# Reordering the end of an attention phase and putting 14 unread matmuls into it

### Which function is being tuned?

```python
h = _L0_tok_ref(L0_tok_log_dt, L0_tok_Lambda, x, 1024)
h = jnp.concatenate([jnp.broadcast_to(cls_tok, (h.shape[0], 1, h.shape[2])), h], axis=1)
h = h + _L0_attn_ref(_layernorm(h, axis=-1), L0_attn_Wqk_w, L0_attn_Wqk_b, L0_attn_Wv_w, L0_attn_Wv_b, L0_attn_Wo_w, L0_attn_Wo_b)
h = h + _L0_ffn_ref(_layernorm(h, axis=-1), L0_ffn_W_org, L0_ffn_lora_down, L0_ffn_lora_up, L0_ffn_lora_keys, L0_ffn_Wq)
h = h + _L1_attn_ref(_layernorm(h, axis=-1), L1_attn_eta)
h = h + _L1_ffn_ref(_layernorm(h, axis=-1), L1_ffn_gamma, L1_ffn_beta, L1_ffn_w1, L1_ffn_b1, L1_ffn_w3, L1_ffn_b3)

# _L0_attn_ref: 8 heads of 16
scores = jnp.einsum('bhqd,bhkd->bhqk', q, k)
attn = jax.nn.softmax(scores, axis=-1) / jnp.asarray(HEAD_DIM ** 0.5, x.dtype)
out = jnp.einsum('bhsl,bhlv->bhsv', attn, v)
return out @ Wo_w.T + Wo_b

# _L0_ffn_ref: a base product, and 8 experts of rank 64 weighted by a router on the mean
base = jnp.einsum('bsi,oi->bso', x, W_org)
q = jnp.einsum('bi,ki->bk', x.mean(axis=1), Wq)
coeffs = jax.nn.softmax(jnp.einsum('bk,ek->be', q, lora_keys) / math.sqrt(K), axis=-1)
delta = jnp.einsum('be,bser,ero->bso', coeffs, jnp.einsum('bsi,eir->bser', x, lora_down), lora_up)
return base + delta * (SCALE * MULTIPLIER)
```

### Which lines change?

Five things are changed. The TensorE list gets 14 `unread` products in four groups (3, 4, 3 and 4): 128 rows by 512 columns of 16 bits, written to a PSUM bank that nobody reads before it is overwritten. The transposes of the first base tile, `org(0)`, move from ahead of the last batch's output product to behind the scales' spread; the class values are cut in 6, 6, 10 and 10 batches where they were cut in 10, 8 and 14, and the mean of batch 29 moves behind the output product. In VectorE's list the class scales and a low half go ahead of the statistics of batch 30. In the last part all three lists bring the router's steps forward and put the expert tiles later. The reading of tile sizes on ScalarE is spread over every second turn of the loop, with one pair of semaphores, `ffn0` and `ffn1`, for all these loads. `Part` only renames semaphores.

```diff
@@ -691,6 +702,8 @@
             aoTh, aoTl = sb2("aoTh", [P, P], F16), sb2("aoTl", [P, P], F16)
             vnew, means = small[:, 256:256 + P + 2 * HEADS], qkv[:, 2, 0:KT]
 
+            def landed(t):
+                return 16 * sum(2 if KT <= i < KT + RT else 1 for i in range(t % 2, t + 1, 2))
             HB = T // HEADS
             late = wpair[:].rearrange("p a j t k -> p (a j t k)").bitcast(F32)
             place = [0]
@@ -747,20 +760,22 @@
                         if b % 2:
                             return
                         t = b // 2
+                        if t > 1:
+                            sp.wait_ge(s[f"ffn{t % 2}"], landed(t - 2))
                         if t < KT:
-                            sp.dma_start(w["raw_org"][:, t, :], dram["org"][t * P:(t + 1) * P, :]).then_inc(s["org"], 16)
+                            sp.dma_start(w["raw_org"][:, t, :], dram["org"][t * P:(t + 1) * P, :]).then_inc(s[f"ffn{t % 2}"], 16)
                         elif t < KT + RT:
                             for kt in (2 * (t - KT), 2 * (t - KT) + 1):
                                 sp.dma_start(w["raw_down"][:, kt, :].rearrange("p (e r) -> p e r", e=EXPERTS),
                                              dram["down"][:, kt * P:(kt + 1) * P, :].rearrange("e p r -> p e r"))\
-                                  .then_inc(s["down"], 16)
+                                  .then_inc(s[f"ffn{t % 2}"], 16)
                         else:
                             j = t - KT - RT
                             if j > 1:
                                 sp.wait_ge(s["x1"], 24 + j)
                             sp.dma_start(w["raw_up"][:, j, :],
                                          dram["up"].rearrange("e r o -> (e r) o")[j * P:(j + 1) * P, :])\
-                              .then_inc(s["up" if j < 2 else "up2"], 16)
+                              .then_inc(s[f"ffn{t % 2}"], 16)
 
                     def bias_rows(b, turn, k):
 
@@ -929,8 +942,6 @@
                         pe.wait_ge(s["xl1l"], b + 1)
                         pe.wait_ge(s["qk"], capped(b + 5))
                         after(pe, s["mean"], b)
-                        if b == B - 3:
-                            pe.wait_ge(cl["pc"], 1)
                         for kt in range(KT):
                             cols = slice(kt * P, (kt + 1) * P)
                             pe.matmul(means[:, kt:kt + 1], xl1h[k % 2][:, cols], ones16[:], start=True, stop=False)
@@ -985,7 +996,8 @@
 
                     def org(kt):
                         if kt == 0:
-                            pe.wait_ge(s["org"], 16 * KT)
+                            pe.wait_ge(s["ffn0"], landed(KT - 2))
+                            pe.wait_ge(s["ffn1"], landed(KT - 1))
                             pe.wait_ge(s["pT"], B)
                         elif kt == 2:
                             pe.wait_ge(cl["aoc"], 2)
@@ -1006,6 +1018,11 @@
                                              skip_group_check=True)
                         if end == B:
                             last.then_inc(cl["oc"], 1)
+
+                    def unread(n):
+                        for _ in range(n):
+                            pe.matmul(big[:, 4:8, :].rearrange("p a b -> p (a b)"), wop[:, 0, 0:P], wop[:, 0, 0:512],
+                                      start=True, stop=True)
 
                     def base(first, end):
                         for kt in range(first, end):
@@ -1033,6 +1050,7 @@
                     at(values_a, B - 1)
                     at(out_b, B - 2)
                     at(values_b, B - 1)
+                    unread(3)
                     pe.wait_ge(cl["z"], 1)
                     for t in range(2):
                         pe.transpose(scores[:, 2 + t, :], z[:, t, 0:P], ident[:])
@@ -1042,18 +1060,22 @@
                     for n in range(3):
                         pe.transpose(class1[0:1, n * P:(n + 1) * P], ctop[:, n:n + 1], ident[:])
                     pe.transpose(class1[0:2 * KT, 3 * P:4 * P], scol[:], ident[:]).then_inc(cl["rows"], 1)
-                    org(0)
+                    unread(4)
                     at(turn_o, B - 1)
-                    class_values(0, 10)
-                    at(mean_x, B - 3)
+                    class_values(0, 6)
+                    unread(3)
                     at(out_bias, B - 1)
                     at(out_a, B - 1)
                     at(out_b, B - 1)
+                    class_values(6, 12)
+                    unread(4)
+                    at(mean_x, B - 3)
                     pe.wait_ge(cl["vec"], 1)
                     pe.matmul(class1[:, 0:4], onesr, vec, start=True, stop=True).then_inc(cl["spread"], 1)
-                    class_values(10, 18)
+                    org(0)
+                    class_values(12, 22)
                     at(mean_x, B - 2)
-                    class_values(18, B)
+                    class_values(22, B)
                     org(1)
                     pe.wait_ge(cl["scale"], 1)
                     pe.wait_ge(cl["aoc"], 1)
@@ -1072,31 +1094,30 @@
                     for kt in range(KT):
                         last = pe.transpose(xlct[:, kt, :], xlc[:, kt * P:(kt + 1) * P], ident[:B, :B])
                     last.then_inc(cl["xlct"], 1)
-                    org(4)
                     pe.wait_ge(cl["meanT"], 1)
                     for kt in range(KT):
                         last = pe.matmul(m8[:, 32:64], w["wrouter"][:, kt, :], meanT[:, kt, :], start=(kt == 0),
                                          stop=(kt == KT - 1))
                     last.then_inc(cl["qr"], 1)
-                    org(5)
+                    org(4)
+                    pe.wait_ge(cl["qrs"], 1)
+                    pe.matmul(m8[:B, 64:64 + EXPERTS], qr, w["keys"], start=True, stop=True).then_inc(cl["sr"], 1)
                     pe.wait_ge(cl["xlcTl"], 1)
                     base(0, 1)
-                    pe.wait_ge(cl["qrs"], 1)
-                    pe.matmul(m8[:B, 64:64 + EXPERTS], qr, w["keys"], start=True, stop=True).then_inc(cl["sr"], 1)
-                    base(1, 2)
-                    org(6)
-                    base(2, 4)
-                    org(7)
-                    base(4, 6)
+                    org(5)
                     pe.wait_ge(cl["er"], 1)
                     pe.transpose(m8[:EXPERTS, 96:96 + B], er, ident[:B, :B]).then_inc(cl["ct"], 1)
-                    base(6, 7)
+                    base(1, 2)
                     pe.wait_ge(cl["cT"], 1)
                     pe.wait_ge(cl["sel"], 2)
                     for j in range(RT):
                         last = pe.matmul(m8[:, 128 + j * B:128 + (j + 1) * B], sel[:, j, :], ccT, start=True, stop=True)
                     last.then_inc(cl["coeft"], 1)
-                    base(7, KT)
+                    base(2, 3)
+                    org(6)
+                    base(3, 4)
+                    org(7)
+                    base(4, KT)
 
                 @block.scalar
                 def _(act):
@@ -1152,17 +1173,14 @@
                             act.activation(q16, raw, ACT.Copy, bias=-MAGIC).then_inc(s["qw"], 1)
 
                     def size(t):
+                        act.wait_ge(s[f"ffn{t % 2}"], landed(t))
                         after(act, s["size"], t)
                         act.activation(junk, w["ffn"][:, 2 + t, :], ACT.Abs, accum_out=topcol[:, t:t + 1]).then_inc(s["size"], 1)
 
                     def sizes(b, turn, k):
 
-                        if b >= KT + 6:
-                            t = b - KT - 6
-                            for first, name, count in ((0, "org", KT), (KT, "down", KT), (KT + RT, "up", 2)):
-                                if t == first:
-                                    act.wait_ge(s[name], 16 * count)
-                            size(t)
+                        if k == 0 and turn < SLOTS - 2:
+                            size(turn)
                     act.activation(wpair[:, 0], w["wqkv"][:, 0:2], ACT.Copy, scale=wscale[:, 0:1]).then_inc(s["whi"], 1)
                     act.activation(wvp[:, 0, :, 0:P], w["wqkv"][:, 2], ACT.Copy, scale=wscale[:, 0:1]).then_inc(s["whi"], 1)
                     act.activation(wop[:, 0], w["wo"], ACT.Copy, scale=wscale[:, 0:1]).then_inc(s["whi"], 1)
@@ -1207,18 +1224,18 @@
                     org(1)
                     rest(2)
                     org(2)
-                    rest(3)
                     org(3)
                     act.wait_ge(cl["xlct"], 1)
                     act.activation(xlcT, xlct, ACT.Copy).then_inc(cl["xlcT"], 1)
                     act.activation(carried["xlcTh"][:], xlct, ACT.Copy, scale=X_SCALE).then_inc(cl["xlcTh"], 1)
+                    rest(3)
                     org(4)
-                    rest(4)
-                    org(5)
-                    rest(5)
                     act.wait_ge(cl["nr"], 1)
                     act.activation(er, sr, ACT.Exp, bias=nr, scale=128.0 ** -0.5, accum_out=esum).then_inc(cl["ee"], 1)
```

(36 more changed lines are left out.)

### What did one profiled run look like?

The page is one execution under the profiler, slowest core; times in us unless marked ns, Lnnn a source line. Parts: engine busy times, 40 slices in busy tenths (PEclk is TensorE's granted clock), DMA queues, the critical chain, the costliest instruction groups (busy, mean ns, idle before and its releaser), DMA issues.

```text
span 1782.4 us, 35761 instructions
## 1 busy us (share of the span) xinstructions
PE 1651.1 (93%) x13931; PEld 1084.2 (61%) x13931; DVE 1435.5 (81%) x3037; ACT 815.0 (46%) x1338; POOL 171.7 (10%) x416
## 2 busy tenths in 40 slices
PE   2488889999999998999999999999999999999986
PEld 1377778888887765555565565555655655556532
DVE  7999779999999773778788787887887878878776
ACT  5699658888988540223323233232232332323321
POOL 1000022222222100000000000000000000000000
PEclk7689979999999769999999999999999999999989
DMA  1163658999988464324324234243242342423311
GB/s 50 36 179 95 140 151 231 246 244 243 256 239 216 143 154 110 74 60 88 92 66 106 65 73 103 59 94 82 65 107 64 79 98 62 109 66 67 89 36 39
DMA packets 349052, 203.83 MB, mean 114 GB/s; under 512 B 299360, under 2 KB 321136, under 8 KB 348944
## 3 DMA queue, kind: packets, MB, share of 16 engines
q1 hardware_dynamic: 348640, 202.25, 46.7%
q10 hardware_dynamic: 304, 0.13, 0.1%
HBM read 59.39 MB, written 71.64 MB: 74 GB/s over the span
## 4 chain that ended last, share of the span: by engine, by line
PE 57%; DVE 3%; issue 0%; DMA 0%; ACT 0%; POOL 0%; DVEq 0%; SPq 0%
PE tw_y L1762 6%; PE tw_y L1761 6%; PE tw_y L1760 6%; PE tw_h L1771 6%; PE tw_h L1839 6%; PE tw_ubank L1748 3%; PE tw_ubank L1750 3%; PE tw_ubank L1749 3%; PE tw_y L1827 3%; PE tw_y L1829 3%; PE tw_y L1828 3%; PE tw_r L1807 1%; PE tw_r L1803 1%; PE tw_r L1805 1%; PE tw_gram L1780 1%; PE tw_r L1804 1%
## 5 line engine op out<-in xcount | busy, mean ns | idle before, releaser
L1963 ACT ACTIVATE tw_q<-tw_yb 128x1024 bf16<-128x1024 f32 x32 | 33.8, 1058 | 430.5 <-DVE tw_yb L1658 430.5
L1990 POOL TENSOR_TENSOR tw_s<-tw_v,tw_mhalf 128x1 f32<-128x1 f32 x32 | 48.6, 1519 | 753.5 <-DVE tw_v L1669 753.5
L1839 PE MATMUL tw_h<-w_quant,tw_q2T 128*128 128x512 bf16 x512 | 118.5, 385 | 0.4 <-DMA tw_q2T<-tw_q 0.4
L1771 PE MATMUL tw_h<-w_quant,tw_qT 128*128 128x512 bf16 x512 | 115.7, 379 | 1.5 <-DVE tw_ob L2048 0.9
L1935 ACT ACTIVATE tw_hb<-tw_hb 128x1024 f32<-128x1024 f32 x32 | 33.8, 1057 | 156.8 <-DVE tw_hb L2082 156.8
L270 PE MATMUL tok_out<-w_ffn,tok_g 128*128 128x256 f32 x192 | 66.5, 432 | 37.4 <-DVE w_ffn L418 20.8
L2126 DVE TENSOR_SCALAR tw_sums<-tw_rrs 1x1 f32 (+1 forms) x32 | 4.5, 142 | 117.9 <-PE tw_ubank L1809 117.9
L1827 PE MATMUL tw_y<-w_ffn,tw_uTh 128*128 128x512 f16 x256 | 97.3, 380 | 0.0
L1760 PE MATMUL tw_y<-w_ffn 128*128 128x512 f16 x256 | 97.0, 379 | 0.0
L1761 PE MATMUL tw_y<-w_ffn 128*128 128x512 f16 x256 | 97.0, 379 | 0.0
L1762 PE MATMUL tw_y<-w_ffn 128*128 128x512 f16 x256 | 97.0, 379 | 0.0
(11 more groups left out here) (588 smaller groups left out, 4920.3 us busy)
## 6 DMA issues: line engine op xcount, KB each, us to landing
x_scratch<-tok_st SPq DMA_DIRECT2D x64, 256.0 KB, 4.3
x_scratch<-w_quant SPq DMA_DIRECT2D x32, 512.0 KB, 3.4
xp_scratch<-w_quant SPq DMA_DIRECT2D x32, 512.0 KB, 5.3
tw_x<-x_scratch SPq DMA_DIRECT2D x32, 512.0 KB, 4.6
out<-tw_ob SPq DMA_DIRECT2D x32, 512.0 KB, 5.1
w_quant<-x_scratch SPq DMA_DIRECT2D x19, 512.0 KB, 4.6
w_ffn<-in_L_ffn_w SPq DMA_DIRECT2D x32, 256.0 KB, 4.0
w_ffn<-x_scratch SPq DMA_DIRECT2D x8, 512.0 KB, 4.5
```

What stands on the lines that cost most here:

```text
L1771: last = pe.matmul(h[:, cols], qT[:, kt, :], w["w1"][:, kt, cols], start=(kt == 0), stop=(kt == KT - 1))
L1839: last = pe.matmul(h[:, cols], q2T[:, kt, :], w["w3"][:, kt, cols], start=(kt == 0), stop=(kt == KT - 1))
```

### How long did it take before?

| | |
|---|---|
| median of 3 runs | 1787.42 us (1785.7 to 1787.79) |
| profiled execution | 1784.11 us |
| its span | 1782.4 us, 35761 instructions |
| TensorE busy | 1651.1 us (93%) |
| VectorE busy | 1435.5 us (81%) |
| ScalarE busy | 815.0 us (46%) |

### What was expected?

It took the serial work from about 600 to 672 us as the bound, TensorE slow at half clock first, then VectorE. 5 to 6 us gained and about 0.5 lost gave 1782.0 us, range 1775.5 to 1788.0.

### Did it help?

The edit saved 0.89% of the run time.

The changed kernel takes 1769.88 us (median of 6 runs, 1763.72 to 1775.18), 16.7 us less than the 1786.56 us of the kernel before beside it. The ratio is 0.9911, with a 95% interval of 0.9891 to 0.9931. Measured a second time it was 1770.33 us against 1784.81, ratio 0.9921 (0.9902 to 0.9940).

The account below looks back on a forecast made before the run.

Parts of the forecast that it names:

- the stretch: From about 600 to 672 us, where attention ends and class rows are finished; claimed serial, with TensorE slow in its first half.
- the sum itself: Whole kernel: 5 to 6 us gained between about 600 and 672 us, about 0.5 lost, giving 1782 us.
- the right side: Whole kernel: the changed kernel is faster, chance 0.60, against 0.28 within 0.2% and 0.12 slower.
- The clock was to come back near 616 us: TensorE before the last residual: clock back near 616 or 617 us, products and class values at half their price.
- the two rises: TensorE's clock rises near 641 and 658 us in the earlier trace, both after four to eight us of wide work.
- wide work ahead brings it back and holds it: TensorE from 611.8 us: added products and transposes give some 4.7 us of gapless wide work, so the clock returns.
- The wait in front of the last residual: VectorE waits 4.32 us for the last output product; the residual was to start near 622.8 instead of 625.64 us.
- what moves behind the product and what is added ahead of it cancel: Around the last output product, unchanged clock: about 1.9, 1.8 and 0.5 us moved behind, 4.2 us of unread products added ahead.
- the ten products ahead of it: Ten unread products ahead of the last output product, 0.42 us each at the low clock, 4.2 us.
- The gain was to go on to the class rows: After the last residual: first scaled tile some 2 us earlier, class attention 3 to 4, normalised class rows about 5.
- The last part was to bring little: Behind the normalised class rows: little more gain, as TensorE still waits, the clock falls again and rest tiles go last.
- The slower way: Clock stays at half: 14 unread products cost 5.9 us on TensorE, some 3 reach the end, 1790 us; slower, chance 0.12.

### Why was the prediction too small?

**The main cause of the 16.7 us lies outside the stretch that the prediction looked at.** With only the tile sizes moved to every second turn of the loop and the second semaphore set folded into the first, the kernel took 1772.86 us against 1784.81, ratio 0.9930; with only the new order and the unread products it took 1783.07 us, ratio 0.9985 with an interval up to 1.0002. The step that failed is the sum itself: it added up 5 to 6 us gained in the stretch alone, and put both parts outside at nothing without a reason. That it had the right side is luck: in the trace the stretch became 1.2 us longer.

- **The loop's sizes were put at nothing.** The prediction says nothing of the loop, though the description of the change names the move. The loop's mean step of 11.1 us looks even; it hides the last third, with steps of 12.35 and 12.17 us, where ScalarE is busy 11.72 us of 12 because a tile size (1.23 us) and a weight rounding (1.05 us) meet in one turn, and where TensorE's clock dips. Over the profiled runs with the old sizes the loop takes 344.0, 344.0, 348.0 and 349.0 us, and over the seven with the new ones 339.9 to 341.5: 346.2 less 340.4 is 5.8 us. The sizes alone made the kernel 6.5 us faster.
- **The semaphore set was read as a renaming.** It drops a clearing and a barrier. In every pair of traces that differ in it alone the gap between the attention phase and the next shrinks by about 2.4 us (6.47 to 4.06; 7.13 to 4.74 and 4.89). Three bare barriers added 1.0 us to that gap, so the clearing is the dear part by elimination, not by a run of its own.
- **The clock was to come back near 616 us and stay through the class values.** Counted from the last softmax of the loop, in one trace it did come back about then (in the window from 610 us, 20 us behind the softmax at 590.36; forecast were 19 behind 597.07), but it fell again within the output product, at 614 to 615 us, while TensorE was busy 5.00 us of 5. In the second trace of the same kernel it did not come back there at all, and in a trace with the old order and no unread product it did, for part of one window (0.84). Over the stretch the clock is 0.65 to 0.70 on the mean in the four traces with 14 products, 0.69 without them in the new order, and 0.66 to 0.72 in the old. The step from "the two rises followed wide work" to "wide work ahead brings it back and holds it" failed with it.
- **The wait in front of the last residual was found rightly, but its end needed neither the unread products nor the clock.** Where the clock came back, VectorE's wait of 4.32 us is gone, and counted from the last softmax the residual starts 2.7 us earlier (28.57 to 25.88 us; the forecast was 2.8). Where it did not, the residual starts at 28.78 us: at an unchanged clock what moves behind the product and what is added ahead of it cancel, as the prediction said. Without the unread products, at a clock of 0.50, it starts at 25.25 us. Moving the transposes, the class values and a mean behind the product was thus enough for the gain, and in the trace where the clock stayed low the ten products ahead of it used the gain up.
- **The gain was to go on to the class rows, 5 us earlier.** They came 2.8 us later. The base tile's transposes now stand behind the scales, ScalarE waits 3.02 us for them, and the first low half is made 1.3 us later (32.71 to 34.00 us behind the softmax); what holds the other 1.5 us was not tried. Without the unread products the class rows come 0.4 us earlier than before the change (48.00 against 48.38).
- **The last part was to bring little.** From the normalised class rows to VectorE's last instruction it takes 24.07 us against 25.63 in these two traces: 1.6 us less.
- **The slower way, 14 products of 0.42 us at a low clock of which some 3 us reach the end, was half true.** Without the unread products the profiled stretch is 71.80 us. With them, in the trace where the clock stays low through the first half as it does without, it is 78.25 us: 6.45 us more, and 4.2 more than before the change. The medians say the other thing: without them the kernel is 3.8 us slower (1774.08 against 1770.33) and the intervals overlap; with twice as many it takes 1774.94 us. What 14 of them are worth stays open, since no trace of a run near 1764 us exists.

What else stays open is the price of the semaphore set. One set alone measured 9.4 us, of which the gap shows 2.4; taken out of the whole change it measured 2.6 to 3.1 us. The rest of the trace of one set alone differs only in unchanged code, by 2.7 us ahead of the loop and 5.9 us behind the gap, and such parts differ by up to as much between the profiles here (1098.9 to 1104.9 us from the next phase to the end, over kernels that share that code).

The Trainium skill, in "TensorE: Matmul & The Clock Gate", Part 1 on the clock gate, says that how many matmuls run slowly after a start changes from run to run of one kernel. No run here counts such matmuls; what the runs show is that the mean clock of one kernel differs between runs, and the time with it: the twelve of the whole change go from 1763.72 us at 0.964 to 1778.17 us at 0.954.

### What carries over to other kernels?

Read a diff for what it does far from its headline: a size read in another turn and a semaphore set less brought more time here than fourteen products and the reordered lists of three engines. A mean step hides alternating ones; list the starts of one instruction per turn and look for an engine that fills its turn. Where one run's clock differs from the next, one trace tells how a wait ends in that run, but only many runs tell what it is worth. Before a gain is put down to the clock, look for the same gain in a trace where the clock stayed low.

### What did the hardware show that was not expected?

- TensorE's clock stays at 0.50 for windows in which TensorE is busy 5.00 us of 5 (600 to 610 and 615 to 625 us after the change).
- The clock came back to 0.84 in a window of the first half of the stretch with 14 unread products in one trace, did not in a second trace of the same kernel, and did in one trace without any unread product.
- A bare barrier of all engines adds about 0.33 us to the gap (three: 6.47 to 7.46 us), a semaphore set with its clearing and barrier 2.4 us.
- Unchanged code behind the gap takes 1098.9 to 1104.9 us from profile to profile.
